# Rows dealt to partitions singly instead of in runs: new row-to-partition mappings in the loads and stores of a fused six-stage network

### Which function is being tuned?

```python
h = _L0_tok_ref(x, ...)                        # conv, silu, layer norm
h = h + _L0_attn_ref(_layernorm(h), ...)       # forward and backward scan block
h = h + _L0_ffn_ref(_layernorm(h), ...)        # top-1 of 8 experts
h = h + _L1_attn_ref(_layernorm(h), ...)       # attention, 8 heads
h = h + _L1_ffn_ref(_layernorm(h), ...)        # top-2 of 8 experts
return h                                       # [8, 750, 128]
```

### What was edited?

In `norm` and both `moe` stages the 125 partitions take the rows k*125+p, as the other stages do: each partition's six rows are then six pieces of 512 B in DRAM. Row numbers (`iota`) and the transposes of `sums` follow, and in `norm` ScalarE's eviction becomes a plain copy instead of one that interleaves. A tile of 384 slots is loaded with slot g*128+p in partition p, so three pieces of 516 B instead of one of 1548 B, and the fill of the slots writes single pieces of 516 B instead of one run per partition. `norm` has buffers for 4 batch elements instead of 8, with the waits that this brings.

```diff
@@ stage_tok, SyncE
-                sp.dma_start(s.rearrange("(p s) c -> p s c", p=128), empty[:, 0:n]).then_inc(filled, 16)
+                sp.dma_start(s.rearrange("(s p) c -> p s c", p=128), empty[:, 0:n]).then_inc(filled, 16)
@@ stage_norm
-    S = B
+    S = 4
@@ stage_norm and stage_moe, tiles(ap)
-            return ap.rearrange("(p k) c -> p k c", p=T)
+            return ap.rearrange("(k p) c -> p k c", p=T)
@@ stage_norm, ScalarE
-                nc.scalar.activation(xT[:, b % S].rearrange("d (p a k) -> d a k p", a=2, k=3),
-                                     pb[b % 2][:, :, 0:3 * T].rearrange("d a (k p) -> d a k p", k=3), ACT.Copy).then_inc(xT_ready, 1)
+                nc.scalar.activation(split(xT[:, b % S]), halves(pb[b % 2]), ACT.Copy).then_inc(xT_ready, 1)
@@ stage_moe, SyncE, load_xg
-                sp.dma_start(xg[:, i % NX], xs_s[i * P:(i + 1) * P].rearrange("(p g) c -> p g c", p=128)).then_inc(xg_loaded[i % NX], 16)
+                sp.dma_start(xg[:, i % NX], xs_s[i * P:(i + 1) * P].rearrange("(g p) c -> p g c", p=128)).then_inc(xg_loaded[i % NX], 16)
@@ stage_moe, TensorE, turn_sums
-                                               sums[:, b % 2].rearrange("d (p k) -> d k p", k=NT)[:, k], ident[:])
+                                               sums[:, b % 2, k * T:(k + 1) * T], ident[:])
@@ stage_moe, GpSimd, name_rows
-                nc.gpsimd.iota(xn[:, b, :, D].bitcast(I32), pattern=[[1, NT]], base=r * B * L + b * L,
-                               channel_multiplier=NT).then_inc(ids_made, 1)
+                nc.gpsimd.iota(xn[:, b, :, D].bitcast(I32), pattern=[[T, NT]], base=r * B * L + b * L,
+                               channel_multiplier=1).then_inc(ids_made, 1)
```

### What does the profiler show before the change?

How to read it: one execution, slowest core, us unless ns; L and a number is a source line. 1 busy time by engine, 2 the same in 40 slices (tenths; PEclk the granted TensorE clock), 3 DMA queues, 4 the chain that set the end, 5 groups by cost and what they waited for, 6 DMA issues and landing times. The chain is left out here.

```text
span 4088.5 us, 56119 instructions
## 1 busy us (share of the span) xinstructions
PE 2995.4 (73%) x13196; PEld 2080.5 (51%) x13196; DVE 2784.4 (68%) x5666; ACT 2179.2 (53%) x4363; POOL 2930.8 (72%) x3129
## 2 busy tenths in 40 slices
PE   4389898888888888541824899999999998303880
PEld 2144444444444444231721688888888887203770
DVE  5198888888888888652631678778778786512762
ACT  5355555555555555351521778768768776502650
POOL 7299888988898889665424779779779775465550
PEclk8699999998998999755965999999999999556995
DMA  5344444344443444352632111111111110423763
GB/s 183 112 107 107 106 104 98 97 100 103 107 106 98 107 105 103 109 171 85 225 124 68 27 31 28 28 32 28 28 32 28 28 31 20 154 69 97 240 209 92
DMA packets 213449, 381.07 MB, mean 93 GB/s; under 512 B 29974, under 2 KB 168452, under 8 KB 202860
## 3 DMA queue, kind: packets, MB, share of 16 engines
q1 hardware_dynamic: 177756, 312.13, 28.0%
q10 hardware_dynamic: 17872, 43.67, 3.0%
q0 software_dynamic: 17472, 21.66, 1.7%
HBM read 269.85 MB, written 82.86 MB: 86 GB/s over the span
## 5 line engine op out<-in xcount | busy, mean ns | idle before, releaser
L879 POOL TENSOR_TENSOR mb_dbu<-mb_du,mb_bb 128x375 f32<-128x375 f32 x1024 | 943.9, 942 | 133.2 <-DVE mb_du L918 69.0
L830 ACT ACTIVATE mb_da<-mb_dt,mb_a_neg 128x375 f32<-128x375 f32 x1024 | 558.8, 569 | 344.7 <-DVE mb_hs L965 304.0
L2216 POOL TENSOR_TENSOR at_pr<-at_pr,at_gs 125x750 f32<-125x750 f32 x384 | 551.9, 1437 | 30.1
L720 PE MATMUL mb_py<-mb_hcd,mb_ident 128*128 128x375 f32 x1152 | 526.2, 544 | 33.3 <-DVE mb_hcd L957 33.2
L2122 DVE TENSOR_TENSOR at_plo<-at_pt,at_phi 125x375 fp32r<-125x375 f32 x768 | 385.3, 544 | 167.8 <-ACT at_phi L2025 155.5
L965 DVE TENSOR_TENSOR_SCAN mb_hs<-mb_da,mb_hs,mb_dbu 128x375 f32<-128x375 f32 x512 | 487.9, 984 | 10.4 <-ACT mb_da L830 6.2
L965 DVE TENSOR_TENSOR_SCAN mb_hs<-mb_da,mb_dbu 128x375 f32<-128x375 f32 x512 | 455.4, 924 | 57.7 <-ACT mb_da L830 28.2
L865 POOL TENSOR_TENSOR mb_hcp<-mb_hs,mb_cc 128x375 f32<-128x375 f32 x448 | 425.6, 950 | 78.2 <-DVE mb_hs L965 71.8
L2025 ACT ACTIVATE at_phi<-at_pt 125x375 fp32r<-125x375 f32 x768 | 331.5, 483 | 142.9 <-PE at_pt L1930 133.2
L2141 DVE TENSOR_REDUCE at_nm<-at_sc 125x1 f32<-125x750 f32 x384 | 356.9, 930 | 53.3 <-PE at_sc L1918 53.0
L957 DVE TENSOR_TENSOR mb_hcd<-mb_hs,mb_cb 128x375 f32<-128x375 f32 x576 | 302.1, 527 | 125.1 <-PE mb_cb L703 123.9
(11 more groups left out here) (238 smaller groups left out, 6191.6 us busy)
## 6 DMA issues: line engine op xcount, KB each, us to landing
mb_bb<-brow SPq DMA_DIRECT2D x128, 750.0 KB, 5.6
f_wb<-wsc SPq DMA_DIRECT2D x62, 1028.0 KB, 5.5
mb_cc<-brow SPq DMA_DIRECT2D x224, 187.5 KB, 3.3
wsc<-f_ws ACTq DMA_DIRECT2D x16, 1024.0 KB, 7.2
at_khh<-at_khh SPq DMA_DIRECT2D x64, 187.5 KB, 2.5
at_kll<-at_kll SPq DMA_DIRECT2D x64, 187.5 KB, 2.9
f_xg<-xs SPq DMA_DIRECT2D x62, 193.5 KB, 5.8
f_wf<-in_f_W ACTq DMA_DIRECT2D x32, 256.0 KB, 5.3
```

What stands on the lines that cost most here:

```text
L720: nc.tensor.matmul(py[:, c, 0:H], ident[:], (hcp if by_pool(n) else hcd)[:, x % 4], start=False, stop=(at_j % (UNITS // 2) >= UNITS // 2 - ...
L830: nc.scalar.activation(da[:, j % DA, 0:H], dt[:, d, c, k * H:(k + 1) * H], ACT.Exp, scale=a_neg[:, d, c, n:n + 1]).then_inc(da_ready, 1)
L879: nc.gpsimd.tensor_tensor(dbu[:, j % 4], du[:, d, c, k * H:(k + 1) * H], bb[:, g % 4, n % BN], ALU.mult).then_inc(dbu_ready, 1)
L2216: nc.gpsimd.tensor_tensor(pr[:, u % 3], pr[:, u % 3], gs[:, c:c + 1].to_broadcast([T, L]), ALU.mult).then_inc(scaled, 1)
```

### What were the times without the change?

| | us |
|---|---|
| median of 3 runs | 4096.79 |
| lowest and highest | 4090.24, 4096.84 |
| the profiled execution | 4090.24 |
| its span in the profile | 4088.5 |

### What was expected?

Transfer engines were taken to pace the stage between MoE and attention; 30 + 11 + 11 + 2 + 3 + 1 (tile loads, four slots) - 1 (ScalarE's plain eviction) = +57 us gave 4153 us, range 4118 to 4195.

### Faster or slower?

Change in run time: +1.2%.

The changed kernel took 4142.75 us (median; 4132.36 to 4157.0) beside 4096.82 us before (4090.24 to 4099.31): 46 us more by these medians of four runs each; over all ten runs of the changed kernel the ratio is 1.012 (95% interval 1.0093 to 1.0147). Two later series of 19 runs of the kernel before had medians of 4102.61 and 4100.61 us, beside which the changed kernel's is 40 to 42 us more. The profiled execution took 4137.41 us, its span is 4135.7 us: 47.2 us above that of before.

What follows compares the result with a forecast made beforehand.

Steps and rivals of the forecast that it cites:

- the fill: Slot fill in the first stage: 43 us in place of about 29, ahead of the stage's first stores; taken as 3 us.
- the price of a piece: Transfers between DRAM and SBUF: a packet of 512 B took 29 ns, also used for the fill's 516 B; 3072 B took 120 ns.
- Transfers over 125 partitions run on 5 engines: Row transfers between DRAM and 125 partitions: 130 GB/s and 0.3 are 5/16 of the fill's rate, read as 5 engines.
- The growth of one such transfer: A transfer over 125 partitions: 3.0 us in rows of 3072 B, 4.4 us in pieces of 512 B, 1.4 us more each.
- the last stretch: End of the second MoE: loads already go by 512 B, only its eight stores grow, 8 x 1.4 = 11 us.
- the stage between MoE and attention: `norm`: two loads and a store per batch element, 3 x 8 x 1.4 = 34 us more, of which 30 expected.
- The front of the first MoE: One load and one store per batch element: 22 us at most, partly behind POOL and DVE, taken as 11 us.
- The front of the second MoE: Its first load gives 2 us more; its later loads are ahead of use.
- The rival: 125-partition transfers: 750 pieces spread over 15 engines, 1.5 us each, VectorE setting the stage, near 4050 us; faster given 0.06.

### Why the sum came out near the measured time, and its terms did not

The prediction was 4153 us with a range of 4118 to 4195, slower; measured were 4142.75 us, slower by 1.2%. The direction held, and so did the mechanism for the smaller half of the loss: smaller pieces in DRAM make transfers longer in stages where transfers set the pace. The larger half came from the fill, which the prediction took as nearly hidden. The terms behind the +57 us were wrong both ways and the errors partly cancelled, so that the sum came near is in part luck.

**The main cause is the fill of the expert slots.** In the first stage it writes zeros and spare row numbers to DRAM, now as 23808 pieces of 516 B instead of one run per partition. This change alone made the kernel 24 us slower (4126.79 against 4102.61 us, 0.63%), and with everything else changed but not the fill it was 20 us slower (4120.66 against 4100.61). The prediction gave the fill 3 us: at 29 ns a piece on 16 engines it was to take 43 us in all, and the first store comes 39 us after the fill's issue. The step that failed is the price of a piece, and with it the wait put at 3 us. Single stores of 516 B at a pitch of 516 B, measured by themselves, ran at about 155 GB/s, some 53 ns a piece and engine, so 23808 x 53 / 16 = 79 us; in the changed kernel the fill ran at 162 to 168 GB/s and its second part landed 75.7 us after its issue. It stands in the queue ahead of the first store of the tokenizer's result, whose issue then took 30.5 us instead of 0.3; GpSimd waits 21.2 us for a free buffer, and the stage goes from 139.7 to 163.0 us. With the same pieces split, half ahead of the first store and half between later ones, the stage took 151.0 us, where it took 165.1 with the fill in one go and nothing else changed, and GpSimd's long wait was gone. So a bit more than half of the stage's loss comes from having the whole fill ahead of the first store. The rest stays with pieces among the later stores; whether it is their wait in the same queue or the load on the transfer engines isn't shown.

**Why a piece of 516 B costs more** is narrowed, not explained. 512 B at a pitch of 512 or 640 B stored at 290 GB/s; 516 B at 640 B at about 245; 516 B at 516 B at about 155; loads of 516 B at 516 B at 293. So only stores pay. At the pitch of 640 B the 4 bytes more cost 3.2 us for 7680 pieces (18.4 against 15.2), and the pitch of 516 B instead of 640 another 7.9 (26.3). Stores of 512 B at a pitch of 516 B were not run, so a drifting start by itself is not priced. The Trainium skill (DMA: Bandwidth & Descriptors, "Specifications") puts the least size for line rate at 512 B and names read-modify-write below it; here 516 B is above that and stores at about half the rate of 512 B, and even 512 B moved 290 GB/s where the fill's runs of 35 and 60 KB moved 427, so the measurements differ from the page and decide here. The same page ("How a descriptor splits into AXI transactions") lets a start off a 256 B boundary cost extra beats on a read; the load of 516 B ran as fast as that of 512 B, so no run here shows that cost.

**Transfers over 125 partitions run on 5 engines**: this step of the prediction held. 7500 stores of 512 B over 125 partitions ran at 109 GB/s and three tenths of the 16 engines, 7680 over 128 partitions at 290 and nine tenths or more. The transfer over 125 partitions carried 5 short packets beside its pieces, those over 128 and 112 carried 16. The Trainium skill (DMA: Bandwidth & Descriptors, "Why a DMA increments its semaphore by 16 and not by 1") says that a DMA uses the largest number of engines up to 16 that divides the slowest dimension of both its sides, which is 5 for 125 and 16 for 112. The trace agrees.

**The growth of one such transfer was mis-sized**: 1.4 us forecast, 0.57 us measured. The prediction priced a piece of 512 B by the summed packet times of the last stretch, at 29 ns. Such a sum counts overlapping packets twice: with a single transfer of 512 B pieces over 125 partitions in flight it gives 34.3% x 16 x 37 us / 7505 = 27 ns, where 109 GB/s over 5 engines give 23.5. For pieces of 3072 B the two agree (120 and 118 ns), so only the short pieces came out too dear. The rates in the stage between MoE and attention give the size: 384,000 B at 130 GB/s before are 2.95 us, at 109 GB/s after 3.52 us.
- The stage between MoE and attention has 24 such transfers: 24 x 0.57 = 14 us, measured 91.4 to 104.7 us, 13.3 (forecast 30). Four buffers instead of eight and the plain eviction were not tried alone; in the changed kernel SyncE waited once for a free buffer, 3.2 us.
- The last stretch has eight stores: 8 x 0.57 = 4.6 us, measured 98.1 to 101.2 us, 3.1, and 1.6 in two other profiles with the same stores (forecast 11).
- The front of the first MoE has sixteen: 9 us of transfers, measured 1.8 us, so most of it is hidden (forecast 11, of 22 us of transfers). The front of the second MoE grew by 1.2 us (forecast 2).

So 30 + 11 + 11 + 2 = 54 us were forecast for stretches that grew by 13.3 + 3.1 + 1.8 + 1.2 = 19.4 us in the profiles, and 3 for the stage that grew by 23.3. Two errors of opposite sign, 35 and 20 us, brought +57 near the measured +46.

**The rival**, that the pieces would be spread over 15 engines and the kernel end near 4050 us, is refuted by the single transfer over 125 partitions: 36.8 us at 109 GB/s, where 15 engines would have taken 15 us.

What stays open: with only the stage between MoE and attention changed, the stage itself was 13.4 us longer in its profile, yet the time rose by 7.4 us, at most 11 by its interval. With only the MoE stages changed the time rose by 3.6 us. The two make 11 us, and both together without the fill made 20. Single profiles of unchanged code differ by as much (the scan stage took 1564.4 to 1579.5 us), so the stage times say more of the parts than these totals do.

### What carries over to other kernels?

Price a transfer by the GB/s of a plateau where nothing else is in flight, not by the share of packet time over the number of packets, as packets overlap. A layout whose pieces in DRAM become single rows is paid where transfers pace a stage; look first for the transfer with the most pieces and for what stands behind it in its queue, for with two buffers one late store stops the engine that fills them. An odd piece such as 512 B of data with 4 B behind it can cost far more to store than the 512 B alone, here 1.75 times as much at its own pitch.

### What did the runs show that was not expected?

- A store of 7680 pieces of 516 B took 26.3 us at a pitch of 516 B and 18.4 us at 640 B; of 512 B it took 15.0 us; a load of 516 B took 15.8 us. The slow stores begin at 290 GB/s and fall after about 2 us.
- 6720 pieces of 512 B over 112 partitions took 14.8 us, 7500 over 125 took 36.8 us.
- By the rate, a piece of 512 B holds one of 5 engines for 23.5 ns and one of 16 engines for 28 ns.
- The summed packet share of 16 engines can stand above 1 (1.26 in the fill).
- The issue of a store behind the fill in its queue held SyncE for 30.5 us.
